# A macaron transformer block on eight cores: eleven small moves in the order of work and the use of PSUM banks

**Profiler page.** The page is one execution under the profiler, slowest core; times in us unless marked ns, Lnnn a source line. Parts: engine busy times, 40 slices in busy tenths (PEclk is TensorE's granted clock), DMA queues, the critical chain, the costliest instruction groups (busy, mean ns, idle before and its releaser), DMA issues.

```text
span 269.9 us, 6019 instructions; the slowest of 8 cores (265.8 to 269.9 us)
## 1 busy us (share of the span) xinstructions
PE 252.8 (94%) x2292; PEld 198.2 (73%) x2292; DVE 172.4 (64%) x508; ACT 137.0 (51%) x303; POOL 43.6 (16%) x110
## 2 busy tenths in 40 slices
PE   7999699999999999999979999799999999999892
PEld 7988578778897778886758888567656666677781
DVE  0542588835577665898565899646997899832233
ACT  2375223885223664223775005647577687677530
POOL 5000400005200007000105263104111111110100
PEclk9999999999999999999999999999999999999998
DMA  4998703079790204950001990044670000000001
GB/s 73 299 218 221 165 1 78 3 182 209 187 165 7 81 0 117 155 80 0 2 0 44 224 165 7 8 114 119 120 117 4 2 2 2 2 4 4 2 0 39
DMA packets 15820, 21.76 MB, mean 81 GB/s; under 512 B 3056, under 2 KB 14064, under 8 KB 15408
## 3 DMA queue, kind: packets, MB, share of 16 engines
q1 hardware_dynamic: 15792, 21.38, 37.4%
HBM read 15.48 MB, written 3.80 MB: 71 GB/s over the span
## 4 chain that ended last, share of the span: by engine, by line
PE 70%; DVE 9%; SPq 8%; ACT 5%; issue 4%; DMA 3%; DVEq 0%; ACTq 0%
PE ps L1196 24%; PE ps L1270 18%; PE ps L1387 7%; PE ps L1371 6%; PE ps L1338 6%; DMA mask<-in_need_row 3%; SPq L625 2%; PE ps L1328 2%; PE ps L1367 2%; PE ps L1347 1%; PE ps L1188 1%; DVE ps L1000 1%; ACT relu L833 1%; SPq L600 1%; PE ps L1394 1%
## 5 line engine op out<-in xcount | busy, mean ns | idle before, releaser
L1270 PE MATMUL ps<-wd,hT 128*128 128x256 f32 x256 | 58.4, 381 | 2.2 <-ACT hT L780 2.2
L1270 PEld LDWEIGHTS ps<-wd,hT 128*128 128x128 f32 x256 | 47.8, 190 | 8.9 <-ACT hT L780 2.8
L1196 PE MATMUL ps<-xT,wall 128*128 128x512 f32 x192 | 51.9, 415 | 0.7 <-DVE mxp L1000 0.6
L1000 DVE CUSTOM_DVE_ANT_0 ps<-ps,mask 128x512 f32<-128x512 f32 x64 | 43.3, 702 | 2.9 <-PE ps L1338 2.7
L1196 PEld LDWEIGHTS ps<-xT,wall 128*128 128x128 f32 x192 | 35.9, 189 | 8.6 <-DVE mxp L1000 0.9
L905 ACT ACTIVATE pr<-ps 128x512 f32<-128x512 f32 (+3 forms) x64 | 28.1, 496 | 12.0 <-PE ps L1371 12.0
L1371 PE MATMUL ps<-Q,K 128*128 128x128 bf16 (+6 forms) x384 | 26.3, 206 | 0.0
L1196 PE MATMUL ps<-wall,xT 128*128 128x264 f32 (+1 forms) x132 | 24.7, 325 | 0.8 <-ACT moe L843 0.6
L833 ACT ACTIVATE relu<-ps 128x512 f32<-128x512 f32 x32 | 19.1, 597 | 11.8 <-PE ps L1196 11.3
L1104 DVE TENSOR_REDUCE mxp<-ps 128x1 f32<-128x512 f32 x32 | 21.0, 686 | 4.4 <-PE ps L1338 4.3
L1371 PEld LDWEIGHTS ps<-Q,K 128*128 128x128 bf16 x384 | 21.4, 98 | 3.0 <-issue 1.1
(11 more groups left out here) (125 smaller groups left out, 369.9 us busy)
## 6 DMA issues: line engine op xcount, KB each, us to landing
k_parts_d<-parts SPq DMA_DIRECT2D x8, 384.0 KB, 3.9
K<-k_parts_d SPq DMA_DIRECT2D x4, 768.0 KB, 12.0
raw_x<-in_xT SPq DMA_DIRECT2D x8, 256.0 KB, 7.9
K<-ones SPq DMA_DIRECT2D x4, 512.0 KB, 6.1
K<-k_parts_d SPq DMA_DIRECT2D x4, 512.0 KB, 6.1
raw_u<-in_up_w SPq DMA_DIRECT2D x4, 256.0 KB, 7.7
wd<-in_down_w SPq DMA_DIRECT2D x1, 1024.0 KB, 11.5
x<-in_x SPq DMA_DIRECT2D x2, 512.0 KB, 8.6
```

Of the source, the lines that this page charges most:

```text
L1000: return nc.vector.tensor_tensor_reduce(scores, scores, mask[:, first:first + w], 1.0, LOWEST, ALU.add, ALU.max, dst)
L1196: mm = nc.tensor.matmul(dst, lhs(a, k), rhs(b, k), start=(n == 0), stop=(n == 3 * len(chunks) - 1))
L1270: mm = nc.tensor.matmul(ps[:, bank_of(ring), 0:D], hid[:, i, P * j:P * j + P], wd[:, i, :], start=(i == 0), stop=(i == IC - 1))
```

**Old kernel.**

| what | before |
|---|---|
| time, median of 3 runs | 272.84 us (271.11 to 273.04) |
| time of the profiled execution | 271.68 us |
| its span on the slowest core | 269.9 us (cores 265.8 to 269.9) |
| TensorE (PE) busy | 252.8 us, 94% |
| VectorE (DVE) busy | 172.4 us, 64% |
| ScalarE (ACT) busy | 137.0 us, 51% |
| GpSimd (POOL) busy | 43.6 us, 16% |
| PE share of the chain that ended last | 70% |

**Task.**

```python
def ffn(z):                                   # z: [2048, 256]
    route = top_k(z @ gate_w, 2).sum(-1)      # 8 logits, the two largest
    h = square(relu(z @ up_w))                # [2048, 1024]
    y = h @ down_w + (z @ expert_w) * route
    return (y - mean(y)) * rsqrt(var(y) + 1e-5) * gamma + beta

x = x + 0.5 * ffn(layernorm(x))
x = x + softmax(causal(Q K^T / 4)) V @ Wo.T   # Q, K, V from layernorm(x)
x = x + 0.5 * ffn(layernorm(x))
```

**Modification.** The turns of the early maxima come 5 pieces after their group and not 3. The turned rows of chunks 1 and 2 (`turn b`, in up loops 2 and 3) come one step earlier, those of chunk 0 both at step 5. In the down products the second maximum comes between the two halves and not after them. In the softmax, the turn of sums of the last phase comes at step 3, and the sums of the last phase wait for fewer copies of sums. One step of the early maxima moves into the second pair. In the tail, both turns of the hidden rows come before the output projection, and the routed product and half a down product are moved. The last turned rows' second half takes its bank from ring 2 and 3. The zeroing of banks 2 and 3 covers 128 columns and not 512.

```diff
-TURN_AFTER = 3
+TURN_AFTER = 5
-LATE_TURN_BANK = 3
...
-            if c and i in (TURN_B, TURN_B + 1):
-                add(("turn", "b", c - 1, i - TURN_B))
+            for h in range(2):
+                if c and i == TURN_B + h - (c > 1) - (c == 1) * h:
+                    add(("turn", "b", c - 1, h))
...
             add(("down0", v))
             if not last and j in (1, 2):
                 add(("xsplit", c + 1, j - 1))
+            if c >= 2:
+                feed(early, 1, "max0")
             add(("down", v))
             add(("root2", v))
-            if c >= 2:
-                feed(early, 1, "max0")
...
-        if at == 1 and NG * f + g:
+        if at == (3 if f == LATE and g else 1) and NG * f + g:
             add(("accT", f - (g == 0), (g - 1) % NG))
...
             elif e[0] == "early":
-                feed(early, len(early), "max0")
+                feed(early, e[1], "max0")
...
-    pair(("v", end - 1, 1), ("root", "b", end), 2)
-    pair(("v", end - 1, 2), ("early",))
+    pair(("v", end - 1, 1), ("early", 1), ("root", "b", end), 2)
+    pair(("v", end - 1, 2), ("early", len(early)))
...
     add(("hturn", 0, 0))
+    add(("hturn", 0, 1))
     add(("proj", OT - 1))
-    add(("hturn", 0, 1))
+    add(("moe", NT))
     add(("turn", "a", second, 0))
-    add(("moe", NT))
+    add(("down0", NT))
     statistics("a", second)
     add(("hid", 1, 0))
     add(("hid", 1, 1))
-    add(("down0", NT))
+    add(("down", NT))
     add(("hturn", 1, 0))
     add(("hturn", 1, 1))
-    add(("down", NT))
...
-            banks[e] = (LATE_TURN_BANK,) if e[1:] == ("b", NC - 1, 1) else (e[3],)
+            if e[1:] == ("b", NC - 1, 1):
+                banks[e] = (rings["k"][used[2] % 2],)
+                used[2] += 1
+            else:
+                banks[e] = (e[3],)
...
-                    nc.vector.memset(ps[:, bank, :], 0.0).then_inc(acc_zeroed, 1)
+                    g = SUM_BANKS.index(bank)
+                    part = ps[:, bank, :] if bank == 1 else ps[:, bank, P * g:P * g + P]
+                    nc.vector.memset(part, 0.0).then_inc(acc_zeroed, 1)
...
-                            pe.wait_ge(acc_out, NG * f + g - (f == LATE and 1 <= g < NG - 1))
+                            pe.wait_ge(acc_out, NG * f + (g if f < LATE else max(0, g - 2)))
```

**Estimate beforehand.** TensorE, busy for 94% of the span, was taken to bound the kernel, so only its idle gaps could be won. 272.8 us less 4.5 us won plus 2.5 us lost gave 270.8 us, range 267.5 to 273.8.

**After the run.** Run time stayed within half a per cent, up by 0.44%.

The changed kernel takes 273.14 us (median of 20 runs, 271.32 to 275.47), the kernel before 271.94 us (20 runs, 270.13 to 273.86). The ratio is 1.0044, with a 95% interval of 1.0024 to 1.0064: slower by 0.44%, some 1.2 us. Some executions of any kernel here run a few per cent longer with a lower clock; medians take in all executions, ratios leave those out.

The account below looks back on a forecast made before the run.

Parts of the forecast that it names:

- the loss of "about 2.5 us": On TensorE, from GpSimd's late last root through VectorE, turned rows and the last turned maxima's bank: about 2.5 us lost.
- The shift of 3 to 4 us on the turned rows: Last root, turned rows and bank of the last turned maxima come some 3 to 4 us later on TensorE, partly hidden.
- strongest way to the other side: GpSimd's wait also stalls the 13th tile's norm, nearly full VectorE hands on all: 6 us lost against 4.5 won, 274.3 us.
- The 2.0 us of the two waits for bank 0 in the fourth chunk: Fourth chunk's up products: turned maxima's 1.3 us wait and the query product's 0.7 us wait are won, 2.0 us.
- at most 0.6 us for the next up product: Last maximum ahead of a down product's second half frees its bank before the next up product: at most 0.6 us won.
- the 0.75 put there (half of 1.5 us): The 1.5 us wait behind the last turned rows is halved at best, since the keys need the same rows.
- 0.4 and 0.3: Softmax: copies of sums no longer holding back the last phase give 0.4 us, the later turn of sums about 0.3.
- 0.7: Tail: its reordering gives perhaps 0.7 us, an estimate.

**Why the prediction was wrong.**

**Main cause of the outcome.** The change wins 6.7 us on TensorE and loses about as much or more in one place, between the last down product of the first step and the turned rows of the last chunk. That stretch grew from 9.15 us to 15.0 us on cores with full clock and to as much as 18.6 us on cores where the clock fell. The loss comes from two of the eleven moves meeting. The second maximum now comes ahead of each tile's second half of the down product, which puts GpSimd's work on the last maxima (it splits them into three bf16 parts) ahead of its root for the last tile. And the turns of maxima on TensorE come later, so that GpSimd waits 5.5 us for one of them at full clock, 6.9 us on the slowest core. With these two moves alone on the kernel before, it took 281.2 us against 272.3. With the late turns alone it took 272.65 us against 272.2: the stretch grew by 1.9 us, and the fourth chunk gave 1.4 us back. The changed kernel took 267.1 us with the maximum put back behind the down product, and 267.35 us with a second buffer for GpSimd's three parts and both moves kept. That last edit takes away only GpSimd's wait.

**The mechanism was named.** The prediction said that GpSimd's root of the last tile would stand behind parts that wait for a turn which had moved behind the fourth chunk, and that the turned rows and bank 0 would be late. The trace shows that chain, at full clock: 5.5 us of wait on GpSimd, 3.9 us of idle time on VectorE behind the root, 2.9 us on TensorE behind the copy of turned maxima.

**The step that failed: the loss of "about 2.5 us", "partly hidden".** Without any fall of the clock it measured 5.8 us. The shift of 3 to 4 us on the turned rows was set off against slack that is not there: TensorE takes its list in order, and the sums and score products that stand behind the blocked turn of maxima ran only after it. And a second wait was left out, 2.3 us for the last tile's `y` (the result of its down product), whose bank the second score product needs. With GpSimd's wait taken away 1.6 us of it stayed, and with the maximum put back none: at most 1.6 us of it come from two maxima ahead of `y` on VectorE, which is busy for 4.6 of the 5 us from 155 to 160 us. About 0.7 us come from GpSimd's wait at the 13th tile, where VectorE stood 1.4 us for the root in the changed kernel and 0.6 us with the second buffer. The prediction had this as its strongest way to the other side, with 6 us lost; the loss at full clock was of that size.

**What was not in the sum at all: the clock.** After the two waits TensorE's granted clock was 0.50 for some microseconds on six of eight cores, 1.2 to 3.6 us more in the stretch. As the slowest core sets the time, most of it is paid: with TensorE kept busy through the waits by products of no use, and the stretch as long as on the cores that kept full clock, the kernel took 270.3 us in place of 273.1. The Trainium skill (TensorE: Matmul & The Clock Gate, section "Part 1: The HAM clock gate") says that activity is what lifts the clock; this pair of runs agrees.

**The gains were put too small, not too large.** The 2.0 us of the two waits for bank 0 in the fourth chunk and at most 0.6 us for the next up product came as 2.8 us. The late turns alone took 1.4 us off that chunk, and the maximum ahead 0.6 us: with it put back, the chunk took 39.6 us in place of 39.0. After the turned rows 3.1 us came, where the terms of the sum were 2.15 us: 0.8 us behind the last turned rows for the 0.75 put there (half of 1.5 us), 1.1 us in the softmax for 0.4 and 0.3, and 1.2 us in the tail for 0.7. In the second chunk, where both turned rows now stand at one step, 0.85 us came that the sum had not; that this move is the reason was not tried by itself. The terms of the forecast add up to 4.75 us, which it took as about 4.5, and 6.7 us were measured. A gain of 2.0 us was forecast and a loss of 1.2 us measured, an error of 3.2 us; the larger gains hid a part of the missed loss, and that was luck.

**Late turns are not free of gain.** With the turns back at 3 pieces in the changed kernel it took 270.3 us, 3 us more than with the second buffer: the query product waits 1.1 us for bank 0 again, and on six cores the clock falls behind it and adds 1.6 us. What each of the other moves brings was not tried one by one, and neither was the maximum ahead alone on the kernel before.

**What to carry to other kernels.**

Where an engine works off one list in order, ask of every step that moves which waits it takes along, and what then stands behind it. Here a small step on GpSimd, idle for 84% of the span, held up the one root that VectorE, a PSUM bank and TensorE needed, and a second buffer of 24 bytes in each partition freed them: the time went from 273.1 to 267.35 us. Count a TensorE wait as possibly more than its length: here waits of 2.3 and 2.9 us brought up to 3.6 us more through the clock. Look at the granted clock of each core behind such a wait, since the slowest core sets the time. When two orders are changed, try them also one at a time: here one alone was neutral, and both together cost 3.6%.

**What the runs showed of the hardware that was not expected.**

The clock fell behind short waits. In the changed kernel TensorE stood for 2.3 us, and on core 5 the clock read 0.50 from about 162 us on, while cores 2 and 7, with the same waits, kept 1.00 from there to 180 us. In the changed kernel with the turns at 3 pieces the clock fell on six cores of eight behind two waits of 0.4 and 1.1 us, 1.5 us together, and on the other two it did not. Core 1 shows, in the columns as above,

```profile
132.00:134.00 2.00, 0.65 (x3) 0.10 (x1) 1.96 (x5) 1.88 (x4) 0.00 (x0) 1.00 0.00 0
134.00:136.00 2.00, 1.86 (x13) 1.90 (x14) 0.95 (x3) 0.18 (x1) 0.67 (x4) 0.85 0.00 0
136.00:138.00 2.00, 2.00 (x6) 1.52 (x6) 0.42 (x1) 0.20 (x1) 0.32 (x2) 0.50 0.00 0
```

In the kernel before, TensorE of core 2 stood for 1.5 us up to 175.1 us and its clock held at 1.00. So with the same order of work cores take different times. Little work was needed to prevent it: 20 useless products, 4.7 us of work inside time that was idle anyway, kept 1.00 in that stretch on all eight cores.
